# Layer 1's normalisation moved from VectorE to ScalarE, with two steps one tile earlier

**Profiler page.** How to read it: one execution, slowest core, us unless ns; L and a number is a source line. 1 busy time by engine, 2 the same in 40 slices (tenths; PEclk the granted TensorE clock), 3 DMA queues, 4 the chain that set the end, 5 groups by cost and what they waited for, 6 DMA issues and landing times.

```text
span 1487.9 us, 18732 instructions
## 1 busy us (share of the span) xinstructions
PE 1454.1 (98%) x6466; PEld 1196.8 (80%) x6466; DVE 1121.0 (75%) x1127; ACT 918.8 (62%) x1051; POOL 17.3 (1%) x39
## 2 busy tenths in 40 slices
PE   8999999999999999999999999999999999999997
PEld 6778888888888888888888888888788888877875
DVE  6888897687575665747476574749888999899998
ACT  5777676566464554636455463647777777766774
POOL 0000000000000000000000000000000000000000
PEclk9999999999999999999999999999999999999999
DMA  5799998797785766758586676769999999999992
GB/s 234 306 353 363 361 346 304 292 356 261 261 332 204 295 249 264 283 210 314 199 305 239 257 281 231 301 257 420 368 377 381 380 379 380 382 363 377 371 369 99
DMA packets 66390, 457.69 MB, mean 308 GB/s; under 512 B 7712, under 2 KB 8096, under 8 KB 12064
## 3 DMA queue, kind: packets, MB, share of 16 engines
q1 hardware_dynamic: 63936, 449.11, 79.1%
q0 software_dynamic: 2400, 7.87, 1.3%
HBM read 448.82 MB, written 8.13 MB: 307 GB/s over the span
## 4 chain that ended last, share of the span: by engine, by line
PE 88%; DVE 5%; ACT 3%; DMA 3%; issue 2%; SPq 0%; ACTq 0%; DVEq 0%
PE acc L577 23%; PE acc L569 22%; PE acc L571 22%; PE acc_partial L571 6%; PE acc_partial L577 6%; PE acc_partial L569 6%; DVE adj_lo L481 4%; DMA ring<-adj_tiles 2%; ACT adj_hi L366 2%; PE h_ps L510 1%; PE turned L532 1%; DVE y L436 1%; PE turned L530 0%; DVE stats L442 0%; ACT part L344 0%
## 5 line engine op out<-in xcount | busy, mean ns | idle before, releaser
L481 DVE TENSOR_TENSOR adj_lo<-ring,adj_hi 128x2048 fp32r<-128x2048 f32 x340 | 772.9, 2287 | 327.9 <-PE acc_partial L577 267.6
L366 ACT CAST adj_hi<-ring 128x1024 fp32r<-128x1024 f32 x680 | 697.5, 1051 | 481.2 <-PE acc_partial L571 278.8
L569 PE MATMUL acc<-adj_hi,h 128*128 128x512 f32 x1024 | 400.2, 391 | 1.8 <-ACT adj_hi L366 1.8
L571 PE MATMUL acc<-adj_hi,h 128*128 128x512 f32 x1024 | 398.7, 389 | 0.0
L577 PE MATMUL acc<-adj_lo,h 128*128 128x512 f32 x1024 | 275.4, 391 | 3.3 <-DVE adj_lo L481 3.3
L569 PE MATMUL acc<-adj_hi,x_hi 128*128 128x512 f32 x656 | 256.8, 391 | 0.0
L571 PE MATMUL acc<-adj_hi,x_lo 128*128 128x512 f32 x656 | 255.4, 389 | 0.0
L577 PEld LDWEIGHTS acc<-adj_lo,h 128*128 128x128 f32 x1024 | 190.7, 188 | 47.1 <-DVE adj_lo L481 8.3
L569 PEld LDWEIGHTS acc<-adj_hi,h 128*128 128x128 f32 x1024 | 192.3, 188 | 42.1 <-issue 2.3
L571 PEld LDWEIGHTS acc<-adj_hi,h 128*128 128x128 f32 x1024 | 192.3, 188 | 39.7
L366 ACT CAST adj_hi<-late_ring 128x1024 fp32r<-128x1024 f32 x160 | 160.8, 1051 | 58.5 <-PE acc L571 29.2
(11 more groups left out here) (60 smaller groups left out, 404.8 us busy)
## 6 DMA issues: line engine op xcount, KB each, us to landing
ring<-adj_tiles SPq DMA_DIRECT2D x340, 1024.0 KB, 5.5
late_ring<-adj_tiles SPq DMA_DIRECT2D x80, 1024.0 KB, 7.3
x_cols<-xT SPq DMA_DIRECT2D x4, 1024.0 KB, 8.8
partials<-stage POOLq DMA_DIRECT2D x15, 256.0 KB, 5.9
partial_in<-partials SPq DMA_DIRECT2D x15, 256.0 KB, 7.3
out<-stage POOLq DMA_DIRECT2D x15, 256.0 KB, 5.8
out<-stage SPq DMA_DIRECT2D x1, 256.0 KB, 2.0
setup<-lin_WT SPq DMA_DIRECT2D x1, 128.0 KB, 2.3
```

The costliest lines, as they stand in the source:

```text
L366: nc.scalar.copy(adj_hi[:, buffer_of(layer, b, shared, j, HI_BUFS, TILE_PIECES), :], memory[:, half * PIECE_COLS:(half + 1) * PIECE_COLS]) ...
L481: nc.vector.tensor_tensor(adj_lo[:, buffer_of(layer, b, shared, t, LO_BUFS), :], slot_of(layer, b, shared, t)[1], adj_hi[:, hi_at:hi_at + ...
L569: nc.tensor.matmul(bank_[:, :], feat_hi[:, chunk + k, :], hi, start=(first and half + k == 0), stop=False)
L571: done = nc.tensor.matmul(bank_[:, :], feat_lo[:, chunk + k, :], hi, start=False, stop=False)
```

**Old kernel.**

| what | value |
|---|---|
| profiled execution: span | 1487.9 us, beside a median time of 1490.99 us |
| busy: TensorE, VectorE, ScalarE | 1454.1 us (98%), 1121.0 us (75%), 918.8 us (62%) |
| VectorE `adj_lo<-ring,adj_hi` L481, 128x2048 | x340, mean 2287 ns |
| ScalarE `adj_hi<-ring` L366, 128x1024 | x680, mean 1051 ns |
| TensorE matmul `acc<-adj_hi,x_hi` L569 | x656, 391 ns each, overlapped |
| ScalarE `std` L349, 128x4 | 293 ns |
| VectorE `rstd` L450, 128x4 | 170 ns |
| layer 1 | from about 1000 us to the end |

**Task.**

```python
def _L0_gnn_ref(features, adj, neigh_W, lin_W):
    h = features @ neigh_W.T
    deg = adj.sum(axis=1, keepdims=True) + 1.0
    h = adj @ h / deg
    return jnp.concatenate([features, h], axis=-1) @ lin_W.T

def _L1_gnn_ref(X, A_hat, w, W_agg):
    agg = jax.nn.relu(jnp.matmul(jnp.matmul(A_hat, X), W_agg))
    s = jax.nn.sigmoid(w)[:, None]
    return s * agg + (1.0 - s) * X

x = _layernorm(x + _L0_gnn_ref(x, adj, ...), axis=-1)   # (x - mean) / sqrt(var + eps)
x = _layernorm(x + _L1_gnn_ref(x, adj, ...), axis=-1)
```

**Change tried.** The square root moves from after piece 14 (the first of tile 7) to after piece 12 (the first of tile 6). VectorE's normalise step moves from tile 7 to tile 6. In layer 0 it still normalises; in layer 1 it makes only the reciprocal and `shift` = -mean * rstd. ScalarE then has a new step after piece 15, which writes `stage` = y * rstd + shift in four instructions, and the wait for the store of the block before moves to it.

```diff
@@ -74,9 +74,9 @@
 
 
 
-ACT_STEPS = {4: "copy sums", 6: "copy partial", 8: "part", 14: "std", 18: "x1 hi"}
+ACT_STEPS = {4: "copy sums", 6: "copy partial", 8: "part", 12: "std", 15: "out", 18: "x1 hi"}
 PE_TURN = 1
-DVE_STEPS = {1: "add partial", 2: "residual", 3: "inverse", 4: "y", 5: "moments", 7: "normalise", 9: "x1 lo"}
+DVE_STEPS = {1: "add partial", 2: "residual", 3: "inverse", 4: "y", 5: "moments", 6: "normalise", 9: "x1 lo"}
 PARTIAL_LOAD = 6
 
 
@@ -130,6 +130,7 @@
         moments = sb("moments", [P, SUBS, 2])
         std = sb("std", [P, SUBS])
         rstd = sb("rstd", [P, SUBS])
+        shift = sb("shift", [P, SUBS])
 
         acc = [bank("acc0"), bank("acc1")]
         acc_partial = bank("acc_partial")
@@ -178,6 +179,7 @@
         moments_made = sem("moments_made")
         std_made = sem("std_made")
         rstd_made = sem("rstd_made")
+        shift_made = sem("shift_made")
         normed_made = sem("normed_made")
         x1_hi_made = sem("x1_hi_made")
         x1_lo_made = sem("x1_lo_made")
@@ -347,6 +349,18 @@
                 elif step == "std":
                     act.wait_ge(moments_made, n + 1)
                     nc.scalar.activation(std[:, :], moments[:, :, 1], ACT.Sqrt, bias=eps[:, :]).then_inc(std_made, 1)
+                elif step == "out" and layer == 1:
+                    act.wait_ge(shift_made, b + 1)
+                    if isinstance(b, int) and b == 0:
+
+                        act.wait_ge(partial_stored, 16 * (BLOCKS - FIRST_SHARING))
+                    else:
+
+                        act.wait_ge(out_done, b * 16)
+                    for s in range(SUBS):
+                        done = nc.scalar.activation(stage[:, s, :], y[:, s, :], ACT.Identity,
+                                                    bias=shift[:, s:s + 1], scale=rstd[:, s:s + 1])
+                    done.then_inc(normed_made, 1)
                 elif step == "x1 hi" and layer == 0:
                     act.wait_ge(normed_made, n + 1)
                     nc.scalar.copy(x1_hi[:, bass.ds(b * SUBS, SUBS), :], y[:, :, :]).then_inc(x1_hi_made, 1)
@@ -449,17 +463,14 @@
                     dve.wait_ge(std_made, n + 1)
                     nc.vector.reciprocal(rstd[:, :], std[:, :]).then_inc(rstd_made, 1)
                     dve.wait_ge(rstd_made, n + 1)
-                    if layer == 1 and isinstance(b, int) and b == 0:
-
-                        dve.wait_ge(partial_stored, 16 * (BLOCKS - FIRST_SHARING))
-                    elif layer == 1:
-
-                        dve.wait_ge(out_done, b * 16)
-                    for s in range(SUBS):
-                        to = stage if layer else y
-                        done = nc.vector.tensor_scalar(to[:, s, :], y[:, s, :], moments[:, s, 0:1],
-                                                       rstd[:, s:s + 1], ALU.subtract, ALU.mult)
-                    done.then_inc(normed_made, 1)
+                    if layer:
+                        nc.vector.scalar_tensor_tensor(out=shift[:, :], in0=moments[:, :, 0], scalar=-1.0, in1=rstd[:, :],
+                                                       op0=ALU.mult, op1=ALU.mult).then_inc(shift_made, 1)
+                    else:
+                        for s in range(SUBS):
+                            done = nc.vector.tensor_scalar(y[:, s, :], y[:, s, :], moments[:, s, 0:1],
+                                                           rstd[:, s:s + 1], ALU.subtract, ALU.mult)
+                        done.then_inc(normed_made, 1)
                 elif step == "x1 lo" and layer == 0:
                     dve.wait_ge(x1_hi_made, b + 1)
                     nc.vector.tensor_tensor(x1_lo[:, nodes, :], y[:, :, :],
```

**Effect.** Slower: a run takes 3.8% more time than it did.

The changed kernel takes 1547.34 us (median of four runs, 1546.43 to 1548.26) against 1490.91 us before (median of four runs): a ratio of 1.0381, 95% interval 1.0367 to 1.0395, so 56.4 us slower. The profiled execution's span went from 1487.9 to 1544.8 us (+56.9). The granted TensorE clock was 1.00 in every stretch but the last of both kernels.

What follows compares the result with a forecast made beforehand. VectorE was taken to pace layer 1's last eight blocks, TensorE layer 0. Losses of 9.8 us (seven short blocks), 1.5 (last and tail), 2.1 (nine and ten tiles), up to 0.5 (longer) summed to 13 to 14: 1504 us, 1498 to 1508.

Steps and rivals of the forecast that it cites:

- the mechanism in the short blocks: Layer 1's last eight blocks: the square root between tile 6's two roundings delays the second, costing VectorE 1.45 us.
- layer 0 is bound by TensorE and should hardly move: All of layer 0: TensorE sets the pace there, so the change adds almost nothing to the time.
- longer blocks of layer 1 have slack to hide the delay: Layer 1 blocks above ten tiles: TensorE and the DMA have more slack, so the loss is up to 0.5 us.
- the short block, +1.4 us predicted: Each eight-tile layer 1 block: net loss after freed VectorE work, the waits and some time given back at "part".
- The wait before the next block's first split: Short layer 1 blocks: VectorE waits another 1.0 us while ScalarE normalises, then rounds the next block's first two pieces.
- The 0.25 us that I let VectorE's wait at "part": Short layer 1 blocks: VectorE's existing 1.16 us wait at "part" shrinks, giving back some 0.25 us of the delay.
- The priced gain: Short layer 1 blocks: VectorE sheds 1.12 us of normalising and gains about 0.2 us, worth 0.85 us a block.
- The rival that was named: TensorE's and VectorE's lead absorbs both waits, leaving 0.85 us gained over nine blocks: about 1484 us; faster had chance 0.05.

**Why the prediction was wrong.**

**Main cause.** The kernel became 56.4 us slower (ratio 1.0381, 1.0367 to 1.0395), and the larger part is one small instruction: the square root, which now stands in ScalarE's queue between the two instructions that round tile 6 to `adj_hi`. It must wait for VectorE's moments (mean and variance), the second rounding waits behind it, and VectorE's split of tile 6 (the subtraction that makes `adj_lo`) waits for that rounding, 1.3 us in each of the 31 blocks of both layers that carry these steps, where before it did not wait there at all; TensorE then waits for the split. With the square root put one piece later, behind both roundings, and all else of the change kept, the kernel took 1506.53 us, 40.8 us less. With the square root moved as in the change, and all else as before, it took 1528.79 us, 37.9 us more than before.

**The rest** is VectorE's normalise step ahead of tile 7's split in place of behind it: alone it gave 1504.65 us (+13.8). The two moves measured singly add up to 51.7 of the 56.4 us. The other 4.7 us come only with the whole change, 3.6 us of them in layer 0 (27.0 us against 17.5 and 5.9), where ScalarE normalises nothing; no run takes them apart. ScalarE's normalisation, which the change is named after, came out near zero: the whole change with the square root behind both roundings took 1506.53 us, and the kernel before with only VectorE's normalise step moved took 1504.65 us. What the normalisation is worth with both steps in their old places was not measured.

**Right: the direction, and the mechanism in the short blocks (those of eight tiles in layer 1).** The prediction was slower (1504 us, 1498 to 1508), by the square root between the two roundings, with 1.45 us of delay to VectorE; 1.3 us were measured. The measured time is nevertheless 39 us above the top of the range, since the same delay was taken to vanish in layer 0 and almost wholly in the longer blocks of layer 1.

**The step that failed: "layer 0 is bound by TensorE and should hardly move", and longer blocks of layer 1 have slack to hide the delay.** The 15 block intervals of layer 0 gave 27.0 us of the loss, 1.9 us in each of the full-length ones, and layer 1's six blocks of eleven to sixteen tiles gave 11.4 us, again 1.9 us each. I had counted 0 for layer 0 and at most 0.5 us for all blocks above ten tiles, so this step accounts for some 38 of the 43 us that lie between the forecast and the measured loss. The slack was summed over a block: in layer 0 VectorE was idle for 3.15 us before each late tile. But those waits come after the steps. With two buffers of `adj_lo`, VectorE can be at most two tiles ahead, and the steps behind the splits of tiles 1 to 4 use this lead up, above all the step of tile 4, two groups of four instructions that hold VectorE for some 2 us. In the trace before, VectorE's split of tile 5 started at 552.62 and took 2.29 us, so it ended at 554.91, and TensorE's matmuls on it started at 555.03: 0.12 us of slack, in the middle of a layer whose TensorE is busy all the time. The delay at tile 6 and the later split of tile 7 fall right behind this narrow place. The rows that show it (VectorE, then TensorE, kernel before) were in the trace all along:

```profile
550.47 1.11 DVE L430 SCALAR_TENSOR_TENSOR y<-turned,inv_deg,y 128x127 f32<-128x127 f32 x4
551.62 0.87 DVE L442 BATCH_NORM_STATS2 stats<-y 128x6 f32<-128x128 f32 x4
552.62 2.29 DVE L481 TENSOR_TENSOR adj_lo<-ring,adj_hi 128x2048 fp32r<-128x2048 f32 x1
```

```profile
555.03 1.13 PE L577 MATMUL acc<-adj_lo,h 128*128 128x512 f32 x4
```

The pair of runs with one extra VectorE instruction of 1.2 us in each layer 0 block shows it directly: with it after tile 4 the kernel took 1502.58 us (ratio 1.0083, 1.0059 to 1.0107), with it after tile 12 it took 1490.30 us (0.9996, 0.9986 to 1.0006). The Trainium skill's page "Perfetto Trace Analysis", section "Optimization Strategy", says that a gap which repeats on the engine that should be saturated can mean that there is not enough SBUF or PSUM to allocate the next tile (buffer count, tile sizes). The trace agrees that the gap repeats: in the first 1000 us of the changed kernel TensorE waited for VectorE's split 32 times, 21.7 us in all and 1.3 us at most, against 5 times and 3.3 us before. Whether more buffers would close it is not shown, as no run here changed their number.

**A term mis-sized: the short block, +1.4 us predicted and +2.05 measured.** The wait before the next block's first split was priced at 1.0 us and was 1.49 us, because ScalarE's four normalising instructions take 1.66 us and not the 1.14 us of the four "part" instructions (layer 1's relu step, also four of 128x128) that they were priced by. Each "part" instruction (364 ns) takes one per-partition operand from memory, its scale, and each of the normalisation (482 ns) two, scale and bias; "part" also reads from PSUM and the normalisation from SBUF, and no run here separates these two differences. The Trainium skill's page "ScalarE: Activation LUTs", section "What ACT_TABLE_LOAD costs", gives 186 ns + 0.833 ns per element, and about 93 ns more for each per-partition pointer operand. An estimate by that page for the normalisation is 186 + 107 + 186 = 479 ns, and the trace agrees with 482 ns; for "part" the estimate is 386 ns, and the trace has 364 ns, the measured figure being the one to use. The 0.25 us that I let VectorE's wait at "part" (which also stands between two roundings of a tile) give back did not come either: it was 1.16 us before and 1.15 us after.

**The priced gain was real and was spent at once.** VectorE's normalising in a short block fell from 1.12 us to a shift of 0.16 us, but VectorE then waits 1.49 us before the next block's first tile, since ScalarE normalises ahead of the roundings that this tile needs. The changed kernel with the square root behind both roundings kept this exchange and had a short block of 24.5 us, against 24.4 us for the kernel before with its normalise step one tile earlier and VectorE still normalising.

**The rival that was named**, that the engines' lead absorbs the waits and the time falls to 1484 us, is refuted by the kernel before with only the square root moved (37.9 us slower). With the square root's delay taken away from the change, the kernel was still no faster than before (1506.53 us).

**What to carry to other kernels.**

Slack of an engine has a place: before adding a wait or moving a step, look in every stage at the very tile it lands on, and compare when its buffer is ready with when the consumer takes it. Idle time of the feeding engine after that tile does not pay for it, and a consumer that is 100% busy over the stage does not mean that its feeder has slack at every tile. In an in-order queue that feeds another engine piece by piece, avoid a step that waits for that other engine between the pieces of one tile: one piece later the square root still waited, and the kernel took 40.8 us less. Price an offloaded step by what stands behind it in its new queue, and with the operands that it will really have.

**What was not expected of the hardware.**

A 128x128 ScalarE activation took 482 ns (median) with scale and bias both from memory and an SBUF source, and 364 ns with only the scale and a PSUM source. An extra VectorE addition of 128x1016 (1.21 us) at a place with slack changed neither the matmuls' pace nor the time (ratio 0.9996), so this VectorE traffic as such took nothing measurable from the other engines here.
